# A graph-layer stack whose first tasks run in a new order: first weights, first nodes graph by graph, then the incidence product

## The chip, the cores and the metric

The kernel runs on the eight NeuronCores of one Trainium2 chip. Each core takes 16 of the 128 graphs and never talks to the others. TensorE (PE) multiplies matrices into eight PSUM banks; VectorE (DVE), ScalarE (ACT) and GpSimd (POOL) work on elements; SyncE (SP) issues the DMAs. The metric is the device time in microseconds of the slowest of the eight cores. Before the change it is 210.47 us, the median of three runs (210.45 to 210.73).

## The reference

There are 128 graphs of 128 nodes with 256 features, each with a weighted adjacency matrix. Four layers follow one another, each added to its input and normalised over the features. Cut to what matters:

```python
x = layernorm(x + relu(concat(x, adj @ x / rowsum(adj)) @ W0.T))        # layer 0
q, k = split(x @ Wqk); w = softmax(mask * (q . (adj @ (k * mask))) / 16)
x = layernorm(x + w * (x @ Wv))                                         # layer 1
H = (adj != 0)                                                          # incidence
D = 1 / (H @ adj[0]);  B = 1 / H.sum(axis=1)
conv = lambda x, W, b: D * (H @ (B * (H.T @ (x @ W.T)))) + b
x = layernorm(x + conv(layernorm(relu(conv(x, W1, b1))), W2, b2) + x)   # layer 2
T = adj * exp(leaky_relu(...)); T = T / rowsum(T)
x = layernorm(x + relu(sum_k (T^k x) @ Wk[k] + bk[k]))                  # layer 3
```

Everything is float32. The incidence product of the text is the product of `H` with its column-scaled transpose, by which the kernel replaces the two steps of a hypergraph convolution by one "mixer" matrix for each graph.

## The kernel before, in words

A core works on 8 pairs of graphs, 0 to 7. A product that must be exact to float32 is made of three passes in a faster 4-byte format: each operand is split in a rounded high part (`..._hi`) and a low rest (`..._lo`), and `three` (lines 806 to 808) multiplies hi by hi, hi by lo and lo by hi. ACT makes the high part (a task called `round_...`), DVE or POOL the low part (`split_...`).

No scheduler runs on the chip. Five strings (`PE_ORDER`, `DVE_ORDER`, `ACT_ORDER`, `POOL_ORDER`, `SP_ORDER`) write out what each engine does, as `task:pair`, with `@n` for the PSUM bank. Each engine walks its own string; a task first waits on the semaphores of what it reads and of whoever used its buffer before, so a task that waits holds up all that stands behind it on its engine. Further strings (`UNIT_...`) say which task's result lies in which slot of SBUF.

The tasks of the start ("ramp") for pair 0 are these. `neighbors:0` multiplies the first nodes, turned (`xT`), by the second half of the first weights (`wb`): 12 matmuls of 256 columns, 6 for each graph. `self:0` does the same with the first half (`wa`). `aggregate:0` multiplies the adjacency by the result of `neighbors:0` (which `round_xwb` and `split_xwb` have split): 6 matmuls. `mixer:0` is the incidence product, 2 matmuls of 129 columns in plain float32 (4 in the trace, where a plain float32 matmul shows as two); it needs `count_edges`, `invert_count` and `scale_inc` on the adjacency. Already the first nodes are split in two halves, graph a and graph b (`round_first_a`, `split_first_a` and so on), but they come in one DMA of 256 KB.

Before any of it PE runs eight warm-up matmuls on the identity matrix `ident` (16 in the trace), which POOL builds first: it waits for semaphore `zeroed` to reach 11, after which the identity is complete. In the kernel before PE then goes through `mixer:0`, `neighbors:0`, `self:0`, `aggregate:0`, `neighbors:1`. SP loads in the order adjacency, first nodes, `wb`, `wa`.

Of the kernel before, what the change touches and what calls it, by code (L numbers as in the profile page):

```python
# [16 lines left out]
WARM_UPS = 8  # L17
# [6 lines left out]
    mixer:0@0 neighbors:0@1 self:0@2 aggregate:0@3 neighbors:1@4 neighbors:2@5 neighbors:3@6 aggregate:1@7 aggregate:2@0  # L24
    self:1@1 self:2@3 self:3@2 aggregate:3@4 mixer:1@5 mixer:2@6 mixer:3@7 neighbors:4@1 neighbors:5@0 neighbors:6@3
    aggregate:4@5 make_g:0@6 neighbors:7@1 flip_x1:0@7 aggregate:5@0 mixer:4@3 self:4@4 self:5@2 aggregate:6@5 mixer:5@6
    keys:0@1 flip_x1:1@7 make_scores:0@3 weigh:0@4 mixer:6@6 mixer:7@1 keys:1@3 flip_x1:2@7 self:6@4 self:7@6 weigh:1@0
    aggregate:7@2 flip_x1:3@3 keys:2@1 spread:1@5 values:0@7 keys:3@4 gather_w:1@0 weigh:2@2 flip_x1:4@5 values:1@3
    flip_x1:5@1 weigh:3@6 keys:4@0 make_bias:0@7 values:2@4 weigh:4@2 keys:5@5 make_mean:0@3 spread:3@1 weigh:5@0 values:3@7
    mix:0@6 mix:1@2 spread:5@5 values:4@3 gather_w:3@0 hidden_a:0@1 hidden_b:0@6 gather_w:5@5 hidden_b:1@2 flip_x1:6@0  # L30
    hidden_a:1@1 flip_h_b:0@4 flip_h_a:0@5 flip_x1:7@6 values:5@7 keys:6@3 keys:7@0 flip_h_b:1@1 weigh:6@2 flip_h_a:1@6
    mix:2@7 weigh:7@3 project:0@5 hidden_b:2@4 spread:7@0 mix:3@6 hidden_a:2@7 project:1@2 gather_w:7@3 convolve:0@1
    hidden_b:3@5 hidden_a:3@0 flip_h_b:2@6 mix:4@7 mix:5@4 flip_h_a:2@1 values:6@3 flip_h_b:3@2 values:7@0 convolve:1@5
    project:2@6 flip_x3:0@7 flip_h_a:3@3 hidden_a:4@4 hop_two_a:0@1 hidden_a:5@0 mix:6@5 hidden_b:4@2 hidden_b:5@6
    flip_x3:1@7 hidden_b:6@3 flip_h_a:4@4 flip_h_b:4@0 flip_h_b:5@5 hidden_a:6@2 hop_two_a:1@6 mix:7@7 convolve:2@4
    flip_h_a:5@0 hop_two_b:0@2 hidden_a:7@5 hop_two_b:1@3 flip_h_a:6@7 flip_h_b:6@4 hidden_b:7@0 project:3@5
    spread_scores:0@7 flip_h_b:7@4 project:4@0 flip_h_a:7@7 spread_scores:1@1 project:5@2 convolve:3@3 convolve:4@6
    project:6@5 project:7@4 convolve:5@0 gather_one_a:0@1 gather_one_a:1@7 gather_one_b:0@2 gather_one_b:1@3 convolve:6@6
# [272 lines left out]
def graph_layers(nc, nodes, nodes_t, w0, wqk, wv1, w1, w2, wk, wk_two, wv3, vectors_in, b1, b2, ab, bk, out):  # L311
# [12 lines left out]
    with ctx:  # L324
# [3 lines left out]
        def sem(name):  # L328
            return ctx.enter_context(nc.semaphore(name))
# [1318 lines left out]
```

## Time and profile before

| | |
|---|---|
| median of three runs | 210.47 us |
| the profiled execution, its own time | 210.57 us |
| its span on the slowest core (core 7) | 208.8 us |
| spans of the eight cores | 206.5 to 208.8 us |
| PE busy on core 7 | 195.8 us, 94% |
| DVE, ACT, POOL busy on core 7 | 160.4, 146.5, 146.8 us |
| read from HBM, written | 12.21 MB, 2.10 MB |

The span runs from the first to the last instruction of a core; 1.8 us of the time lie outside it. All times in rows are from the start of the core's own span. A row of the trace gives start, duration, engine, line, operation, output, inputs and the shape; behind it, in brackets, the idle time of the engine before it and what ended that. Durations of neighbouring matmuls overlap, so the rate at which PE works is read from the distance between two starts.

### The profile page before, as it was taken

What the parts mean: (1) busy time and instruction counts of PE and PEld (TensorE: products, weight loads), DVE (VectorE), ACT (ScalarE), POOL (GpSimd) and SP (SyncE); (2) the same over time, 40 slices, a digit from 0 to 9 for tenths busy, and PEclk for the clock granted to TensorE, in tenths of its full rate; (3) what the DMA queues carried; (4) which work ended last, traced back from release to release, by engine and by line L of the source; (5) the groups of instructions that cost most, each with busy time, mean ns of one, the idle gap of its engine ahead of it and who ended that gap; (6) DMA issues with size and microseconds to landing.
All of it is one profiled execution on the core that took longest, in us unless ns stands there. A gap on an engine that the chain in (4) does not pass through costs nothing.

```text
span 208.8 us, 4768 instructions; the slowest of 8 cores (206.5 to 208.8 us)
## 1 busy us (share of the span) xinstructions
PE 195.8 (94%) x1505; PEld 188.9 (90%) x1505; DVE 160.4 (77%) x527; ACT 146.5 (70%) x322; POOL 146.8 (70%) x259
## 2 busy tenths in 40 slices
PE   4599999999999999999999999999999999999940
PEld 4599999999999988999899889999999999999930
DVE  1527467887558599985899789986599995998994
ACT  5438989999992798755883984385339977757522
POOL 5268999999999989169584930287957494765783
PEclk9999999999999999999999999999999999999995
DMA  4899984768200000000000000001000023011004
GB/s 129 235 284 291 240 212 109 214 138 245 81 25 5 0 2 3 0 0 3 2 2 3 0 0 0 5 0 39 16 0 3 0 82 99 27 55 50 23 27 151
DMA packets 10260, 14.61 MB, mean 70 GB/s; under 512 B 1398, under 2 KB 5884, under 8 KB 10236
## 3 DMA queue, kind: packets, MB, share of 16 engines
q1 hardware_dynamic: 10236, 14.31, 24.2%
q8 instruction: 12, 0.20, 0.4%
q14 instruction: 12, 0.10, 0.2%
HBM read 12.21 MB, written 2.10 MB: 69 GB/s over the span
## 4 chain that ended last, share of the span: by engine, by line
PE 91%; DVE 5%; POOL 1%; issue 1%; ACT 1%; POOLq 0%
PE bank L806 24%; PE bank L808 23%; PE bank L807 23%; PE bank L927 4%; PE bank L968 3%; PE bank L826 3%; PE bank L987 3%; PE bank L958 2%; PE bank L791 2%; PE bank L1037 1%; PE bank L836 1%; DVE y_out L1536 1%; DVE stats L1373 1%; DVE y_out L1546 0%; DVE y_out L1553 0%
## 5 line engine op out<-in xcount | busy, mean ns | idle before, releaser
L806 PE MATMUL bank<-w_hi,units_split 128*128 128x256 f32 (+1 forms) x160 | 51.5, 322 | 2.3 <-DVE w_lo L1320 2.3
L808 PE MATMUL bank<-w_hi,units_split 128*128 128x256 f32 (+1 forms) x160 | 49.8, 311 | 0.0
L807 PE MATMUL bank<-w_lo,units_split 128*128 128x256 f32 (+1 forms) x160 | 49.7, 311 | 0.0
L806 PEld LDWEIGHTS bank<-w_hi,units_split 128*128 128x128 f32 x160 | 31.3, 196 | 3.6 <-DVE w_lo L1320 2.6
L808 PEld LDWEIGHTS bank<-w_hi,units_split 128*128 128x128 f32 x160 | 31.2, 195 | 1.5
L807 PEld LDWEIGHTS bank<-w_lo,units_split 128*128 128x128 f32 x160 | 31.3, 196 | 1.0
L737 POOL TENSOR_TENSOR rstd<-variance_eps,minus_half 128x2 f32<-128x2 f32 x39 | 27.3, 700 | 3.1
L1148 ACT ACTIVATE units_middle<-units_middle,offset,rstd 128x256 f32<-128x256 f32 x48 | 26.0, 594 | 3.2 <-POOL offset L740 3.0
L1358 DVE TENSOR_TENSOR units_split<-bank,units_split 128x512 fp32r<-128x512 f32 x32 | 21.7, 684 | 7.1 <-ACT units_split L1138 6.7
L1373 DVE BATCH_NORM_STATS2 stats<-units_middle 128x6 f32<-128x256 f32 x48 | 17.4, 410 | 2.7 <-POOL units_middle L761 2.7
L806 PE MATMUL bank<-wk_hi,units_split 128*128 128x256 f32 x64 | 18.4, 288 | 0.0
L807 PE MATMUL bank<-wk_lo,units_split 128*128 128x256 f32 x64 | 18.0, 282 | 0.0
L808 PE MATMUL bank<-wk_hi,units_split 128*128 128x256 f32 x64 | 18.0, 281 | 0.0
L1172 ACT ACTIVATE units_split<-units_middle 128x512 fp32r<-128x512 f32 x16 | 10.1, 631 | 7.9 <-DVE units_middle L1485 5.6
L713 POOL TENSOR_TENSOR units_split<-units_middle,units_split 128x512 fp32r<-128x512 f32 x8 | 10.4, 1304 | 7.3 <-ACT units_split L1172 7.2
L691 POOL TENSOR_TENSOR units_split_half<-units_narrow,units_split_half 128x256 fp32r<-128x256 f32 x8 | 5.9, 738 | 13.1 <-ACT units_split_half L1172 13.1
L806 PE MATMUL bank<-units_split,units_split_half 128*128 128x256 f32 x48 | 14.3, 299 | 0.2 <-POOL units_split L713 0.2
L767 POOL TENSOR_TENSOR units_middle<-units_middle,b_all 128x512 f32<-128x512 f32 x8 | 10.2, 1289 | 5.8 <-ACT units_middle L1228 5.8
L735 POOL TENSOR_TENSOR mean_minus<-moments,minus_one 128x2 f32<-128x2 f32 x31 | 6.5, 211 | 10.7 <-DVE moments L1381 10.5
L1138 ACT ACTIVATE units_split<-bank 128x512 fp32r<-128x512 f32 x16 | 9.5, 597 | 6.4 <-PE bank L968 3.8
L808 PE MATMUL bank<-units_split,units_split_half 128*128 128x256 f32 x48 | 13.7, 285 | 0.0
L807 PE MATMUL bank<-units_split,units_split_half 128*128 128x256 f32 x48 | 13.7, 284 | 0.0
(177 smaller groups left out, 668.2 us busy)
## 6 DMA issues: line engine op xcount, KB each, us to landing
xT_in<-in_nodes_t SPq DMA_DIRECT2D x8, 256.0 KB, 7.0
x_in<-in_nodes SPq DMA_DIRECT2D x8, 256.0 KB, 4.1
out<-y_out SPq DMA_DIRECT2D x7, 256.0 KB, 2.0
adjT_in<-in_nodes_t SPq DMA_DIRECT2D x8, 128.0 KB, 6.7
adj_in<-in_nodes_t SPq DMA_DIRECT2D x8, 128.0 KB, 6.7
masks_in<-in_nodes SPq DMA_DIRECT2D x8, 128.0 KB, 5.8
adj_c<-in_nodes_t SPq DMA_DIRECT2D x8, 128.0 KB, 3.5
units_wide<-in_w SPq DMA_DIRECT2D x2, 512.0 KB, 4.4
```

The source lines that it names most:

```text
L713: pool.tensor_tensor(flat(of(hop_lo, t)), flat(of(hop_whole, t)), flat(of(hop_hi, t)).bitcast(F32), ALU.subtract)\
L737: last = pool.tensor_tensor(rstd[:, norm, t.pair], variance_eps[:, norm, t.pair], minus_half[:], ALU.pow)
L767: pool.tensor_tensor(of(x2_twice, t), of(x2_twice, t), b2_all[:].unsqueeze(1).broadcast_to([P, PAIR, F]), ALU.add)\
L806: pe.matmul(dst, rows[0], columns[0], start=start, stop=False)
L807: pe.matmul(dst, rows[0], columns[1], start=False, stop=False)
L808: return pe.matmul(dst, rows[1], columns[0], start=False, stop=stop)
L927: last = pe.matmul(bank[:, b * N:(b + 1) * N], of(keysT, t)[:, c, b], whole[:, c, b], start=c == 0, stop=c == FC - 1)
L1138: act.activation(as_row(of(dst, t)), bank_of(source, t)[:, 0:width], ACT.Copy)\
L1148: last = act.activation(x, x, ACT.Identity, bias=offset[:, norm, t.pair, b:b + 1], scale=rstd[:, norm, t.pair, b:b + 1])
L1172: act.activation(flat(of(hi, t)), flat(of(full, t)), ACT.Copy).then_inc(S[task], 1)
L1358: dve.tensor_tensor(as_row(of(lo, t)), bank_of(source, t)[:, 0:width], as_row(of(hi, t)).bitcast(F32), ALU.subtract)\
L1373: last = dve.bn_stats(stats[:, norm, t.pair, b], of(NORMED[norm], t)[:, b])
```

## The change

Six things change. The loads at the start go `wb`, first nodes of graph a, first nodes of graph b, adjacency, `wa`: the first nodes come in two DMAs (`load_first_a`, `load_first_b`, 128 KB each, in rows of 512 bytes where the whole load has rows of 2 KB). ACT and DVE split in the same order. PE does `neighbors:0` first, then `mixer:0`, `aggregate:0`, `self:0`. The warm-ups are ten, not eight, and read a tile of zeros (`warm`) that POOL writes first of all, so that they don't wait for the identity. A new task `keep_warm:0` puts six more such matmuls between `neighbors:0` and `mixer:0`. `make_bias:0` (one matmul, once in the kernel) moves up from late in the program to the place behind `self:0`. And all the strings are written anew to the end of the program.

```diff
-WARM_UPS = 8
+WARM_UPS = 10
+KEEP_WARM = (6,)
...
+            def graph_of(ap, b):
+                return ap.rearrange("p (c b n) -> p c b n", c=FC, b=PAIR)[:, :, b]
+
+            def load_first(b, task):
+                def go(t):
+                    sp.dma_start(graph_of(xT_in(t), b), graph_of(nodes_t[t.pair][:, XT:XT + FC * PAIR * N], b)).then_inc(LOADED[task], 16)
+                return go
...
         @block.gpsimd
         def _(pool):
+            pool.memset(warm[:], 0.0).then_inc(warm_zeroed, 1)
             pool.memset(ident[:, :], 0.0).then_inc(zeroed, 1)
...
+            pe.wait_ge(warm_zeroed, 1)
+
+            for _ in range(WARM_UPS):
+                pe.matmul(banks[0][:, 0:P], warm[:], warm[:], start=True, stop=True)
+
             pe.wait_ge(zeroed, 11)
 
-            for _ in range(WARM_UPS):
-                pe.matmul(banks[0][:, 0:P], ident[:, :], ident[:, :], start=True, stop=True)
+            def keep_warm(t):
+
+                for _ in range(KEEP_WARM[t.pair]):
+                    pe.matmul(bank_of("keep_warm", t)[:, 0:P], warm[:], warm[:], start=True, stop=True)
...
             def round_first(b, task):
                 def go(t):
-                    landed(act, xT_loaded, t)
+                    act.wait_ge(LOADED[("load_first_a", "load_first_b")[b]], 16)
```

In the order of PE at the head of the program, before (`ident` is the identity; the inputs of lines 806 to 808 are `wb` and the first nodes, those of line 958 the incidence):

```order
L791 MATMUL bank0<-ident 128x128 x8
L958 MATMUL bank0<-units_inc,units_narrow 128x129 x2
L806 MATMUL bank1<-w0_hi,units_split 128x256
L807 MATMUL bank1<-w0_lo,units_split 128x256
L808 MATMUL bank1<-w0_hi,units_split 128x256
```

The same place in the changed kernel (line 805 are the warm-ups, 827 to 829 the three passes of `neighbors:0`, of which the first three and the last two stand here, 812 `keep_warm:0`, 979 the incidence product):

```order
L805 MATMUL bank0<-warm 128x128 x10
L827 MATMUL bank0<-w0_hi,units_split 128x256
L828 MATMUL bank0<-w0_lo,units_split 128x256
L829 MATMUL bank0<-w0_hi,units_split 128x256
...
L828 MATMUL bank0<-w0_lo,units_split 128x256
L829 MATMUL bank0<-w0_hi,units_split 128x256
L812 MATMUL bank1<-warm 128x128 x6
L979 MATMUL bank1<-units_inc,units_narrow 128x129 x2
```

The incidence product has moved behind the twelve matmuls of `neighbors:0`, with six matmuls on zeros ahead of it.

In the order of ACT at the head of the program, before:

```order
L1131 ACTIVATE units_split_half<-adjT_in 128x256
L1213 ACTIVATE units_inc<-adjT_in 128x2
L1215 ACTIVATE units_inc<-units_narrow,edge_inv 128x128 x2
L1125 ACTIVATE units_split<-xT_in 128x2x128 x2
L1222 ACTIVATE units_narrow<-bank0 128x256
L1172 ACTIVATE units_split_half<-units_narrow 128x256
L1097 ACTIVATE w0_hi<-units_middle 128x512 x2
L1119 ACTIVATE units_split<-xT_in 128x512
L1138 ACTIVATE units_split<-bank1 128x512
```

And now (1118 is `round_wb`, then `round_wa`; 1148 the halves of the first nodes; 1161 `round_xwb:0`; 1236 and 1238 `scale_inc:0`; 1245 `copy_mixer:0`; 1134 `round_bias:0`):

```order
L1118 ACTIVATE w0_hi<-units_middle 128x512
L1148 ACTIVATE units_split<-xT_in 128x2x128 x2
L1154 ACTIVATE units_split_half<-adjT_in 128x256
L1161 ACTIVATE units_split<-bank0 128x512
L1236 ACTIVATE units_inc<-adjT_in 128x2
L1238 ACTIVATE units_inc<-units_narrow,edge_inv 128x128 x2
L1118 ACTIVATE w0_hi<-units_middle 128x512
L1245 ACTIVATE units_narrow<-bank1 128x256
L1140 ACTIVATE units_split<-xT_in 128x512
L1195 ACTIVATE units_split_half<-units_narrow 128x256
L1134 ACTIVATE bias_rows<-bk_in 3x256 x2
```

The rounding of `wb` stood behind the copy of the mixer, and so behind PE's first product; it is now ACT's first work. The scaling of the incidence stands behind the rounding of what `neighbors:0` gives.

## Rows read from the trace of the kernel before

**Rows 1.** The head of the page, slowest core.
```profile
span 208.8 us, 4768 instructions; the slowest of 8 cores (206.5 to 208.8 us)
```
**Rows 2.** Spans and mean granted clock of three of the eight cores.
```profile
core 0: 207.8 us, clock 0.977
core 3: 206.5 us, clock 0.990
core 7: 208.8 us, clock 0.987
```
**Rows 3.** PE on core 7, timeline of the start: start us, us, engine, line, operation.
```profile
2.69 3.79 PE L791 MATMUL bank<-ident 128*128 128x128 f32 x16 [2.69 <-POOL ident L649]
6.27 1.07 PE L958 MATMUL bank<-units_inc,units_narrow 128*128 128x129 f32 x4
9.61 0.58 PE L806 MATMUL bank<-w_hi,units_split 128*128 128x256 f32 x1 [2.27 <-DVE w_lo L1320]
9.99 0.41 PE L807 MATMUL bank<-w_lo,units_split 128*128 128x256 f32 x1
...
15.32 0.41 PE L808 MATMUL bank<-units_split,units_split_half 128*128 128x256 f32 x1
...
15.93 0.29 PE L806 MATMUL bank<-w_hi,units_split 128*128 128x256 f32 x1
```
**Rows 4.** PE on core 3, the first matmul of `neighbors:1`.
```profile
13.53 0.28 PE L806 MATMUL bank<-w_hi,units_split 128*128 128x256 f32 x1
```
**Rows 5.** PE on core 0: clock falls, clock is back, first matmul of `neighbors:1`.
```profile
10.66 0.42 PE L808 MATMUL bank<-w_hi,units_split 128*128 128x256 f32 x1
...
14.07 0.28 PE L806 MATMUL bank<-units_split,units_split_half 128*128 128x256 f32 x1
...
14.79 0.28 PE L806 MATMUL bank<-w_hi,units_split 128*128 128x256 f32 x1
```
**Rows 6.** Core 0, busy times in one window; PEclk is the granted clock.
```profile
12.00:14.00 2.00, 2.00 (x11) 2.00 (x11) 1.17 (x5) 1.40 (x3) 1.50 (x2) 0.50 0.87 225
```
**Rows 7.** Core 7, first work of SP and POOL in the timeline.
```profile
0.73 0.38 SPq L558 DMA_DIRECT2D adjT_in<-in_nodes_t  x1
1.16 0.42 SPq L554 DMA_DIRECT2D xT_in<-in_nodes_t  x1
1.63 0.89 SPq L610 DMA_DIRECT2D units_middle<-in_w  x2
```
```profile
0.72 0.20 POOL L636 MEMSET ident<- 128x128 f32 x1 [0.29 <-POOLq L1641]
```
**Rows 8.** DMA of first nodes, then `wb`, on core 7: KB, us from issue to landing.
```profile
xT_in<-in_nodes_t SPq DMA_DIRECT2D x1, 256.0 KB, 2.6
units_middle<-in_w SPq DMA_DIRECT2D x1, 256.0 KB, 3.6
```
**Rows 9.** The same two on core 0.
```profile
xT_in<-in_nodes_t SPq DMA_DIRECT2D x1, 256.0 KB, 5.3
units_middle<-in_w SPq DMA_DIRECT2D x1, 256.0 KB, 5.6
```
**Rows 10.** ACT and DVE on core 7, timeline of the start.
```profile
4.03 0.68 ACT L1215 ACTIVATE units_inc<-units_narrow,edge_inv 128x128 f32<-128x128 f32 x2
4.62 0.71 ACT L1125 ACTIVATE units_split<-xT_in 128x256 fp32r<-128x256 f32 x2
...
8.11 1.13 ACT L1097 ACTIVATE w_hi<-units_middle 128x512 fp32r<-128x512 f32 x2
8.76 0.79 DVE L1320 TENSOR_TENSOR w_lo<-units_middle,w_hi 128x512 fp32r<-128x512 f32 x1 [0.42 <-ACT w_hi L1097]
...
12.57 0.60 ACT L1138 ACTIVATE units_split<-bank 128x512 fp32r<-128x512 f32 x1 [2.20 <-PE bank L808]
```
**Rows 11.** The group of `split_bias:0` on core 7.
```profile
L1340 DVE TENSOR_TENSOR bias_rows<-bk_in,bias_rows 3x256 fp32r<-3x256 f32 x1 | 1.0, 982 | 0.0
```
**Rows 12.** Core 7, busy times from 20 to 60 us: PE, PEld, DVE, ACT, POOL.
```profile
20.00:60.00 40.00, 40.00 (x335) 39.62 (x334) 26.45 (x113) 38.86 (x98) 37.36 (x58) 1.00 0.63 170
```

More of the change, by code:

```diff
@@ L23 @@
 PE_ORDER = """
[L24 to L38, printed above, removed]
@@ L134 @@
-UNIT_SPLIT = """
-    xT:0@0 xT:1@1 xwb:0@2 xT:2@3 xT:3@4 xwb:1@5 xwb:2@6 xwb:3@7 xT:4@8 xT:5@9 xT:6@10 xwb:4@11 xT:7@0 xwb:5@2 xwb:6@5
-    xwb:7@6 x1T:0@1 x1T:1@3 x1T:2@4 x1T:3@7 x1T:4@11 x1T:5@2 zT:0@8 zT:1@9 x1T:6@5 hT_b:0@10 hT_a:0@0 x1T:7@6 hT_b:1@1
-    hT_a:1@3 zT:2@4 projected_parts:0@7 zT:3@11 projected_parts:1@8 hT_b:2@9 zT:4@2 hT_a:2@0 zT:5@10 hT_b:3@4 x3T:0@1
-    hT_a:3@3 projected_parts:2@7 zT:6@11 x3T:1@5 hT_a:4@6 hT_b:4@8 hT_b:5@0 zT:7@9 hT_a:5@2 hT_a:6@10 hT_b:6@11 hT_b:7@7
-    projected_parts:3@9 hT_a:7@3 projected_parts:4@4 projected_parts:5@6 projected_parts:6@8 projected_parts:7@0 x3T:2@2
-    hop:0@9 x3T:3@4 x3T:4@10 hop:1@11 x3T:5@3 hop:2@7 hop:3@6 hop:4@8 x3T:6@0 x3T:7@1 hop:5@9 hop:6@5 hop:7@11"""
+    neighbors:0@0 keep_warm:0@1 mixer:0@1 aggregate:0@2 self:0@3 make_bias:0@4 neighbors:1@5 self:1@6 neighbors:2@7 neighbors:3@0
@@ new lines @@
+    aggregate:1@1 aggregate:2@4 mixer:1@2 mixer:2@3 aggregate:3@5 self:2@7 self:3@0 mixer:3@1 neighbors:4@6 neighbors:5@4
+    make_g:0@2 flip_x1:0@7 neighbors:6@3 neighbors:7@1 values:0@6 keys:0@4 aggregate:4@2 flip_x1:1@7 mixer:4@5 mixer:5@3
+    mixer:6@0 make_scores:0@1 self:4@2 mixer:7@7 keys:1@5 weigh:0@4 weigh:1@1 aggregate:5@3 self:5@0 spread:1@7 flip_x1:2@5
+    self:6@2 aggregate:6@4 self:7@1 keys:2@3 flip_x1:3@0 aggregate:7@7 weigh:2@5 gather_w:1@4 values:1@2 keys:3@3
+    flip_x1:4@7 values:2@0 flip_x1:5@4 weigh:3@5 values:3@6 keys:4@1 keys:5@2 weigh:4@3 spread:3@7 make_mean:0@5 weigh:5@4
@@ L160 @@
+    hop_whole:6@4 hop_whole:7@5"""
 UNIT_NARROW = """
[L161 to L163 removed]
+    incT:0@0 mixer:0@1 incT:1@2 incT:2@3 adj_masked:0@4 incT:3@5 incT:4@6 adj_masked:1@7 mixer:1@8 mixer:2@9 mixer:3@10
@@ L164 @@
+    incT:5@11 incT:6@0 adj_masked:2@2 adj_masked:3@3 incT:7@5 mixer:4@6 mixer:5@11 mixer:6@0 mixer:7@5 adj_masked:4@4
+    adj_masked:5@7 adj_masked:6@2 adj_masked:7@3 edge:0@4 edge:1@7 edge:2@1 edge:3@8 edge:4@9 edge:5@2 edge:6@3 edge:7@10"""
 UNIT_INC = """
@@ L797, in take @@
             def take(t, task):
-                if BEFORE[task, t.pair]:
+                if BEFORE[task, t.pair] and BEFORE[task, t.pair][0] != "keep_warm":
                     user, pair = BEFORE[task, t.pair]
@@ L1079, in zero_graph @@
                 return go
-            run(PE_ORDER, dict({"self": self_product}, zero_a=zero_graph(0, "zero_a"), zero_b=zero_graph(1, "zero_b"), make_g=make_g, make_mean=make_mean, make_scores=make_scores,
+            run(PE_ORDER, dict({"keep_warm": keep_warm, "self": self_product}, zero_a=zero_graph(0, "zero_a"), zero_b=zero_graph(1, "zero_b"), make_g=make_g, make_mean=make_mean, make_scores=make_scores,
                 neighbors=neighbors, aggregate=aggregate,
```

216 lines of the change are left out of this document (115 added, 101 removed).

## The prediction, made before the changed kernel ran

> **What bounds the kernel now.** I first read the head of the page and the list of cores. The slowest core sets the time, and it spans 208.8 us [rows 1]; core 3 ends 2.3 us sooner though all have the same work [rows 2]. So something at the start or the end differs from core to core. Next I read PE's own timeline of the start. On core 7 PE idles until the identity is ready (2.69 us), runs the warm-ups to 6.5, the incidence product to about 7.3, idles 2.27 us until the low part of `wb` is made, and starts `neighbors:0` at 9.61 [rows 3]. From 20 to 60 us it is busy 40.00 of 40.00 us [rows 12], and the tail is not touched in substance by the change. PE is the bound behind the ramp, so what counts is when it gets through the ramp.
>
> I take as milestone the first matmul of `neighbors:1`, which is PE's fifth task. It starts at 15.93 us on core 7 [rows 3], 13.53 on core 3 [rows 4], 14.79 on core 0 [rows 5]. Subtracted from the spans 208.8, 206.5 and 207.8 [rows 2] this leaves 192.9, 193.0 and 193.0 us. A microsecond won before the milestone has therefore reached the end whole, over a spread of 2.4 us. That is what carries the forecast.
>
> The cores differ there by the clock. Between 9.99 and 15.32 us core 7 starts 25 matmuls, 0.213 us apart [rows 3]; that distance on core 0 goes with a granted clock of 0.50, which is 1.2 GHz [rows 5, 6]. From 15.53 on core 7 starts one every 0.12 us, at 2.4 GHz (the row of 15.32 and that of 15.93, four passes later, stand on the two sides of the change [rows 3]). Core 0 worked at the full clock at 9.60, fell back at about 10.6 after an idle gap of 2.27 us like that of core 7, and was fast again at 14.07 [rows 5]. Core 3, with its milestone at 13.53, never fell back. `neighbors:0`, `self:0` and half of `aggregate:0` ran slow on core 7, 27 matmuls: 27 x 0.093 = 2.5 us.
>
> The Trainium skill ("TensorE: Matmul & The Clock Gate", "What's actually happening") holds that the ramp penalty is under 1% of a typical span and that one shouldn't fit to a count of slow matmuls, since it varies from run to run. By the first half the clock could give back at most 2.1 us here. The trace doesn't agree with the size: 2.5 us is 1.2% of this span. It agrees with the second half: the same program shows none on core 3 and 27 on core 7.
>
> **The warm-ups.** They start when POOL's first tile is written. That memset starts at 0.72 and takes 0.20 [rows 7], so I put PE's start at 0.95 in place of 2.69. The 16 of before took 3.79 us, 0.237 each [rows 3]; 20 take 4.74 at the low clock, ending at 5.7, and 2.4 at the full clock. The extra two cost nothing where PE would wait for data anyway.
>
> **The first nodes and `wb`.** `wb` is now SP's first load: issue 0.73 [rows 7], 256 KB. The nearest rows are the first nodes of before, 2.6 us on core 7 and 5.3 on core 0 with 128 KB ahead of them [rows 8, 9]; I take 3.3 us as its landing on a core like 7 and 4.5 on one like 0. Graph a is issued at 1.16 with the same 384 KB up to its end as the first nodes had: it lands at 3.8 (core 7) to 6.5 us (core 0). Graph b is third. The third load of before landed 3.6 and 5.6 us after 1.63, at 5.2 and 7.2, with 640 KB up to its end where now there are 512 KB. I take these as they are. ACT and DVE need 0.35 and, at half of the 0.79 for `wb`, 0.4 us for a graph; for `wb` 0.6 and 0.79 [rows 10]. So `neighbors:0` is ready for graph a at 5.2 (core 7) or 7.3 (core 0), for graph b at 6.0 or 8.0. On core 7 it starts straight behind the warm-ups at 5.7 and ends at E = 8.3, if the clock is still low (12 x 0.213 = 2.6), or at 7.2. On core 0 it ends at E = 9.3 (low clock, 6 x 0.213 behind 8.0) or 8.7.
>
> **From E to the milestone.** ACT does `round_xwb:0` (0.60) and `scale_inc:0` (the small copy of 0.1 to 0.2 and 0.68), 1.6 us with the hand-offs [rows 10]; meanwhile PE does `keep_warm:0`, 12 passes. At the full clock these take half of 12 x 0.237, 1.4 us, and are hidden; at the low one 2.8 us, and then they are 1.2 us late. Then `mixer:0` (4 passes took 0.87 at the low clock [rows 3], so 0.44), `aggregate:0` 6 x 0.12 = 0.7, `self:0` 12 x 0.12 = 1.45: together E + 4.2. `wa` is rounded behind `scale_inc:0`, at E + 2.2, and split at E + 2.9, in time for `self:0` at E + 2.8.
>
> Then comes a wait that wasn't there. `make_bias:0` stands behind `self:0` and needs `split_bias:0`. On ACT `round_bias:0` comes behind `round_wa`, `copy_mixer:0` (0.4), `round_xT:1` (0.6) and `round_mixer:0` (0.4), done at about E + 4.1; the DVE step takes 0.98 us [rows 11], so PE is released at about E + 5.0. Everything behind it on PE, `neighbors:1` first, waits 0.8 us. The matmul itself is only moved. The milestone is E + 5.0.
>
> On a core like 7 that gives 13.3 at the latest, 2.6 us sooner. On a core like 0 it gives 13.7 to 14.3 and, if the idle stretches between the end of the warm-ups (5.7) and graph b (8.0) let the clock fall for a while, up to 15. The slowest of eight cores counts, and with loads that land like those of core 0 on several of them one will have some of the fallen clock too. I take 14.2 for it: 15.93 - 14.2 = 1.7 us off the span, 207.1.
>
> **Behind the milestone.** The matmuls are the same ones, and I cost their new sequence at nothing. What hides it is PE's queue of independent products. If that cover is gone, ACT decides: it is busy 38.86 of 40 us from 20 to 60 [rows 12], so PE can only run 1.7 us earlier there if ACT has saved as much before. Its waits were there: 2.20 us behind `neighbors:0` alone [rows 10]. Below nothing is possible too, since a better sequence can't make a PE faster that never idles: the gain from it is bounded by zero in that stretch, the loss by the 1.7 us themselves.
>
> The profiled execution took 210.57 us with a span of 208.8, and 207.1 makes 208.9; that execution lies 0.1 over the median, so on the scale of the median the forecast is **208.8 us**.
>
> **The rivals.** *All loads land early.* With `wb` ahead and smaller pieces every core may look like core 7: milestone 13.3 at most, and 12.9 with a warm clock; span 205.9 to 206.2, time about 207.6. For it speaks that only the order, not the amount, is at hand; against it the 5.3 us of core 0 for its second load.
>
> *ACT is the floor from 20 to 60.* Then part of the gain comes back as waits of PE behind ACT between 20 and 60 us. Up to the milestone ACT has done about as much as before (bias more, one node tile less), so the loss is between 0.4 us and all 1.7; I take 1.1, which makes 209.9. For it speaks 97% busy; against it that core 3 passed the milestone 2.4 us ahead of core 7 and lost nothing of that up to its end [rows 2, 4].
>
> *Slower: a slow clock stretches the new work on the path.* On a core whose graph b lands late PE idles between 5.7 and 8 us. If the clock is low at E and stays low, `keep_warm:0` takes 2.8, the mixer 0.87, `aggregate:0` 1.28, `self:0` 2.56: E + 7.5, with E = 9.3 a milestone of 16.8 (the bias row is long made by then), 0.9 us later than now: 210.57 + 0.9 = 211.4. It decides from the point where the milestone on one core passes 15.93, that is, where the clock is not back within about 4 us of E. For it speaks core 7, slow for 5.7 us from 9.61 on; against it that the warm-ups now keep PE busy for 4.7 us without a gap and `keep_warm:0` closes the next. The half loads could do the same by themselves if rows of 512 bytes took twice as long; no load of before shows that.
>
> The Trainium skill ("DMA: Bandwidth & Descriptors", "Specifications") puts the least size for full rate at 512 bytes, which these rows just reach; by that rule this last way is shut. No run here shows it yet.
>
> **How the numbers follow.** The forecast has 0.45, early loads 0.22, ACT 0.20, the slow clock 0.13. A difference under 0.2% (0.4 us) can't be told from none. The first two are faster; ACT splits 0.13 faster, 0.06 same, 0.01 slower; the clock 0.02 same, 0.11 slower. Sum: faster 0.80, same 0.08, slower 0.12. The range reaches from 207.2, early loads on all cores and little else, to 210.4, where the rest of the slow clock is left out.
>
> **What would show it.** Right: warm-ups starting near 0.95; `neighbors:0` starting at 5.7 to 7.3 on every core; `mixer:0` within 1.7 us of the end of `neighbors:0`; a wait of PE for `bias_rows` of about 0.8 us; the milestone at 13 to 14.5 and 193 us from there to the end on each core. Wrong: span minus milestone growing beyond 193.5 (ACT, or the new sequence), PE waits for ACT or POOL between 15 and 60 us, or a distance of 0.21 us between matmuls beyond 12 us. The forecast falls as a whole if the first half lands later than 8 us.

## The result, and the profile after

The changed kernel is slower by 1.1%. It took 213.55 us (median of four runs, 212.47 to 233.52) where the kernel before took 210.6 us beside it (210.45 to 211.11). The ratio is 1.0114, 95% interval 1.0079 to 1.015; runs in which one half of the chip is disturbed, like that of 233.52, count in no ratio of this text. The forecast was 208.8 us with a range up to 210.4. The profiled execution took 213.19 us. The head of its page and the list of cores (span, mean granted clock), to be laid beside [rows 1] and [rows 2]:

```profile
span 211.4 us, 4799 instructions; the slowest of 8 cores (207.9 to 211.4 us)
```
```profile
core 0: 210.2 us, clock 0.989
...
core 3: 208.4 us, clock 0.987
...
core 6: 211.4 us, clock 0.970
```

Core 3, the best of before, is 1.9 us longer though its clock is nearly as good; core 6 is the slowest now and has the lowest clock. To separate the two, I take milestone and rest as the prediction did, on all eight cores: the start of `neighbors:1`, and the span less that.

| kernel | milestones, us | rest, us |
|---|---|---|
| before | 13.53 to 15.93, mean 14.7 | 192.9 to 193.1 |
| after | 12.52 to 14.0 on seven cores, 16.18 on core 6, mean 13.6 | 195.1 to 195.9 on six cores, 197.0 and 197.5 on cores 2 and 0 |

So the start was won on seven cores, and the rest, which was to stay at 193.0, grew on every core: from 192.9 to 195.1 where it is shortest, which is 2.2 us, and by up to 4.5 us on core 0. PE of core 3 in the timeline of the start (to be laid beside [rows 3] and [rows 4]):

```profile
7.42 1.50 PE L812 MATMUL bank<-warm 128*128 128x128 f32 x12
8.94 0.71 PE L979 MATMUL bank<-units_inc,units_narrow 128*128 128x129 f32 x4
...
12.29 0.38 PE L1052 MATMUL bank<-bias_rows,bias_pick 128*128 128x256 f32 x1 [0.29 <-DVE bias_rows L1363]
12.52 0.28 PE L827 MATMUL bank<-w_hi,units_split 128*128 128x256 f32 x1
```

`neighbors:0` ends at 7.4, the fillers take 1.50 us at the full clock, and the wait for the bias row is there (0.29 us before the matmul of line 1052). The same engine on core 6:

```profile
8.24 0.58 PE L827 MATMUL bank<-w_hi,units_split 128*128 128x256 f32 x1 [1.50 <-DVE units_split L1586]
8.62 0.41 PE L828 MATMUL bank<-w_lo,units_split 128*128 128x256 f32 x1
...
9.69 2.76 PE L812 MATMUL bank<-warm 128*128 128x128 f32 x12
12.24 1.07 PE L979 MATMUL bank<-units_inc,units_narrow 128*128 128x129 f32 x4
...
16.18 0.28 PE L827 MATMUL bank<-w_hi,units_split 128*128 128x256 f32 x1
```

This is the slow-clock rival of the prediction, row by row: graph b came late, PE idled 1.50 us in the middle of `neighbors:0`, and the clock was low afterwards (granted 0.50 from 8 to 14 us on this core). The passes stand 0.21 us apart, the twelve of the filler take 2.76 us instead of 1.50, the incidence product 1.07 instead of 0.71. What held it up stands in ACT's timeline of core 6:

```profile
7.31 0.42 ACT L1148 ACTIVATE units_split<-xT_in 128x256 fp32r<-128x256 f32 x1 [2.51 <-DMA xT_in<-in_nodes_t]
```

Where the rest lost, I read from busy times by stretch (columns: stretch, its length, busy time and count of PE, PEld, DVE, ACT and POOL, granted clock, DMA share, GB/s). Core 3 before:

```profile
160.00:180.00 20.00, 20.00 (x170) 19.96 (x169) 16.81 (x59) 15.81 (x40) 13.40 (x20) 1.00 0.17 54
180.00:195.00 15.00, 15.00 (x127) 14.87 (x125) 13.86 (x42) 10.10 (x23) 10.33 (x19) 1.00 0.10 37
```

and after:

```profile
160.00:180.00 20.00, 19.93 (x165) 19.45 (x164) 18.15 (x51) 15.66 (x39) 14.41 (x26) 1.00 0.14 47
180.00:195.00 15.00, 14.44 (x122) 14.26 (x121) 14.41 (x49) 9.77 (x24) 9.93 (x20) 1.00 0.12 46
```

The busy share of PE hardly tells it (19.93 of 20 us), its count does. From 160 to 195 us PE does 287 matmuls where it did 297, at a full clock; ten matmuls at 35 us / 297 are 1.2 us. That is the largest piece. DVE is busier there for fewer instructions: 18.15 us for 51 where it had 16.81 for 59. The one long wait of PE in this stretch, core 3:

```profile
181.78 0.27 PE L829 MATMUL bank<-wk_hi,units_split 128*128 128x256 f32 x1
182.62 0.36 PE L827 MATMUL bank<-w_two_hi,units_split 128*128 128x258 f32 x1 [0.56 <-DVE units_split L1381]
```

PE waits for a low part that DVE makes late (`split_x3T:6`). DVE is late because of this, DVE and POOL of core 3 in one timeline:

```profile
177.76 1.29 POOL L727 TENSOR_TENSOR units_split<-units_middle,units_split 128x512 fp32r<-128x512 f32 x1 [1.26 <-ACT units_split L1195]
177.84 1.76 DVE L1569 SCALAR_TENSOR_TENSOR y_out<-y_out,units_middle 128x512 f32<-128x512 f32 x1
179.01 1.19 POOL L718 TENSOR_TENSOR units_narrow<-units_narrow,adj_c 128x256 f32<-128x256 f32 x1
```

and in the kernel before:

```profile
176.08 0.69 DVE L1546 SCALAR_TENSOR_TENSOR y_out<-y_out,units_middle 128x512 f32<-128x512 f32 x1
176.12 1.25 POOL L708 TENSOR_TENSOR units_split_half<-units_narrow,units_split_half 128x256 fp32r<-128x256 f32 x1 [0.53 <-ACT units_split_half L1267]
```

The step of line 1569 (1546 before) is the last of `sum_out`; it adds the output of the layer and its input, both in SBUF. Its shortest time is 0.69 us, two of the seven in the new order take 1.8 us (pairs 0 and 2, at 165.51 and 177.84), on every core. In the order of before none of them takes more than 0.98; that of pair 3 takes 0.94 there and 0.69 now. The times fit one engine waiting for the other from inside its instruction. POOL began at 177.76 and held until 179.05; DVE, which began 0.08 later, ended at 179.60, 0.55 us behind that; POOL's next step began at 179.01 and ended at 180.20, 0.60 behind DVE. Before the change DVE began 0.04 us ahead of POOL, kept its 0.69, and POOL was the one that took 1.25 us (0.74 is its usual time for that form). So for pair 2 the new order turns a collision round: the wait moves from POOL, whose lateness costs PE nothing here (20.00 of 20.00 us busy), to DVE, for which PE waits. For pair 0 DVE began 0.48 us ahead of POOL's step before the change and nothing took much longer (161.80, 0.69 us; 162.28, 1.35 us on core 3); now POOL begins 0.03 us ahead of it and DVE takes 1.82.

The Trainium skill ("SBUF — State Buffer", "SBUF: two separate sides") calls the pair of SBUF ports that DVE and GpSimd share an exclusive lock, for which a DVE operation with two SBUF inputs and a GpSimd operation that reads SBUF compete: whichever starts first keeps it for its whole instruction and the other blocks. The trace agrees with it, in both directions (1.76 and 1.25 us above).

### The profile page after: what moved, and what is told of

It reads as the page before. It is cut to its first block, busy times and chain, and to the rows that moved or that the text cites. A ratio compares the mean times of both kernels' runs of the same rounds, so it can differ in the third digit from the quotient of the medians.

```text
span 211.4 us, 4799 instructions; the slowest of 8 cores (207.9 to 211.4 us)
## 1 busy us (share of the span) xinstructions
PE 199.2 (94%) x1521; PEld 190.8 (90%) x1521; DVE 164.2 (78%) x527; ACT 145.0 (69%) x322; POOL 146.9 (69%) x260
## 4 chain that ended last, share of the span: by engine, by line
PE 79%; DVE 13%; DMA 3%; issue 2%; ACT 1%; SPq 0%; POOLq 0%; POOL 0%; DVEq 0%; ACTq 0%
PE bank L827 20%; PE bank L829 20%; PE bank L828 20%; PE bank L989 3%; PE bank L948 3%; PE bank L1008 3%; PE bank L847 3%; DMA xT_in<-in_nodes_t 3%; DVE y_out L1567 2%; DVE y_out L1569 2%; PE bank L979 2%; DVE y_out L1559 1%; DVE units_middle L1547 1%; DVE stats L1396 1%; PE bank L812 1%
## 5 line engine op out<-in xcount | busy, mean ns | idle before, releaser
L827 PE MATMUL bank<-w_hi,units_split 128*128 128x256 f32 (+1 forms) x160 | 50.8, 318 | 2.3 <-DVE units_split L1586 2.3
L829 PE MATMUL bank<-w_hi,units_split 128*128 128x256 f32 (+1 forms) x160 | 49.1, 307 | 0.0
L828 PE MATMUL bank<-w_lo,units_split 128*128 128x256 f32 (+1 forms) x160 | 48.9, 306 | 0.0
L827 PEld LDWEIGHTS bank<-w_hi,units_split 128*128 128x128 f32 x160 | 30.5, 190 | 4.0 <-DVE units_split L1586 1.7
L829 PEld LDWEIGHTS bank<-w_hi,units_split 128*128 128x128 f32 x160 | 30.3, 190 | 1.4
L828 PEld LDWEIGHTS bank<-w_lo,units_split 128*128 128x128 f32 x160 | 30.6, 191 | 1.0
L827 PE MATMUL bank<-units_split,units_split_half 128*128 128x256 f32 x48 | 14.7, 305 | 0.3 <-POOL units_split L727 0.2
L727 POOL TENSOR_TENSOR units_split<-units_middle,units_split 128x512 fp32r<-128x512 f32 x8 | 10.3, 1291 | 5.4 <-ACT units_split L1195 5.4
L829 PE MATMUL bank<-units_split,units_split_half 128*128 128x256 f32 x48 | 13.8, 287 | 0.0
L828 PE MATMUL bank<-units_split,units_split_half 128*128 128x256 f32 x48 | 13.8, 287 | 0.0
L695 POOL TENSOR_TENSOR units_split<-xT_in,units_split 128x512 fp32r<-128x512 f32 x7 | 9.0, 1296 | 5.6 <-ACT units_split L1140 5.4
L705 POOL TENSOR_TENSOR units_split<-units_middle,units_split 128x512 fp32r<-128x512 f32 x8 | 10.3, 1288 | 3.2 <-ACT units_split L1195 3.2
```

The source lines that it names most:

```text
L695: pool.tensor_tensor(flat3(of(xT_lo, t)), xT_in(t), flat3(of(xT_hi, t)).bitcast(F32), ALU.subtract).then_inc(S["split_xT"], 1)
L705: pool.tensor_tensor(flat(of(lo, t)), flat(of(full, t)), flat(of(hi, t)).bitcast(F32), ALU.subtract).then_inc(S[task], 1)
L727: pool.tensor_tensor(flat(of(hop_lo, t)), flat(of(hop_whole, t)), flat(of(hop_hi, t)).bitcast(F32), ALU.subtract)\
L827: pe.matmul(dst, rows[0], columns[0], start=start, stop=False)
L828: pe.matmul(dst, rows[0], columns[1], start=False, stop=False)
L829: return pe.matmul(dst, rows[1], columns[0], start=False, stop=stop)
```

## The experiments

**Theory 1**: the new sequences behind the start cost about 2 us by themselves, and the new start is worth what its milestones say. **Theory 2**: the new start gives part of its gain back behind the milestone, whatever the sequences, because data or other engines can't follow. I took the start and the strings apart.

### The new start with the old sequences (ramp_only)

The changed kernel's code with the strings of before, whose heads alone are rewritten (`-` is before, as in the next section):

```diff
-    mixer:0@0 neighbors:0@1 self:0@2 aggregate:0@3 neighbors:1@4
+    neighbors:0@1 keep_warm:0@0 mixer:0@0 aggregate:0@3 self:0@2 neighbors:1@4
```

> The whole new start (loads, splits, zero-tile warm-ups, six filler matmuls, new order of the first tasks) with every string behind it as in the kernel before; the bias product stays late. Theory 1, the rewritten sequences behind the start cost about 2.2 us and the start itself is a gain: first matmul of neighbors:1 at 12.5 to 14 us on most cores and up to 16 on one with a slow clock, and from there to the end 193.0 us on every core, so 208 to 210.5 us. Theory 2, an early start is given back because ACT, POOL and the loads can't follow: the same milestone, but 194.5 us or more from there to the end, so 211 to 213 us.

Measured: 211.17 us (210.01 to 211.94), ratio 1.0014 [0.9991, 1.0037]. Milestones 12.56 to 13.8 on seven cores and 14.98 on one, but the rest is 194.5 to 194.65 on seven and 195.7 on one. Nothing is won. Core 7, PE's waits in its timeline from 12 to 60 us, and the POOL steps that end them:

```profile
12.57 0.36 PE L827 MATMUL bank<-w_hi,units_split 128*128 128x256 f32 x1 [0.23 <-POOL units_split L695]
16.87 0.36 PE L827 MATMUL bank<-w_hi,units_split 128*128 128x256 f32 x1 [0.97 <-POOL units_split L695]
```
```profile
11.13 1.29 POOL L695 TENSOR_TENSOR units_split<-xT_in,units_split 128x512 fp32r<-128x512 f32 x1 [3.28 <-ACT units_split L1140]
...
15.43 1.30 POOL L695 TENSOR_TENSOR units_split<-xT_in,units_split 128x512 fp32r<-128x512 f32 x1
```

PE runs into the low parts of the nodes of later pairs, which POOL makes; the second wait, 0.97 us, is most of the 1.6 us by which the rest has grown. It comes at a fixed distance: on core 7 PE goes on 4.30 us behind the milestone (12.57), and on core 5, whose milestone is the latest (14.98), at 19.28, again 4.30 behind it. The rows say why. The milestone itself is released by POOL's `split_xT:1`, here and on six other cores. That step waits for ACT's `round_xT:1`, which stands in ACT's string right behind `copy_mixer:0`, and this one waits for PE's incidence product, which now comes after `neighbors:0` (core 7):

```profile
10.15 0.38 ACT L1245 ACTIVATE units_narrow<-bank 128x256 f32<-128x256 f32 x1 [0.28 <-PE bank L979]
10.43 0.62 ACT L1140 ACTIVATE units_split<-xT_in 128x512 fp32r<-128x512 f32 x1
```

From the milestone on POOL works almost without a pause (7.84 of 8.00 us from 12 to 20), so it hands over `split_xT:3` at the same distance however late the milestone is. Before the change POOL was ahead:

```profile
10.63 1.29 POOL L681 TENSOR_TENSOR units_split<-xT_in,units_split 128x512 fp32r<-128x512 f32 x1
```

That is core 3 of before: `split_xT:1` ends 1.6 us ahead of the milestone (13.53), where now it ends 0.15 ahead (12.42 and 12.57), and PE never waits for POOL there. So the loss isn't the price of an early milestone. It comes with the new order of the first tasks, by which POOL idles 3.28 us for its first later nodes and then is only just ahead of PE, and it is as large on a late core as on an early one. This is read from the rows of one execution; no run rounds `xT:1` ahead of the copy of the mixer.

### The old start with the new sequences (orders_only)

The kernel before, with all strings of the changed one behind its old heads.

```diff
-    mixer:0@0 neighbors:0@1 self:0@2 aggregate:0@3 neighbors:1@4 neighbors:2@5 ...
+    mixer:0@1 neighbors:0@0 self:0@3 aggregate:0@2 make_bias:0@4 neighbors:1@5 self:1@6 ...
```

> The start as in the kernel before (one load for the first nodes, eight warm-ups on the identity, incidence product first) and every string behind it as in the changed kernel. Theory 1, the sequences cost by themselves: from the first matmul of neighbors:1 to the end 195 us in place of 193.0, about 212.6 us. Theory 2, the early start is given back: 193 us from there, about 210.5 us.

Measured: 214.37 us (213.46 to 214.57), ratio 1.0168 [1.0135, 1.0202]. Rest 194.8 to 196.0, mostly 195.0: the new sequences cost 2.0 us with the old start as well. The time is 1.8 us above what was expected because PE's passes were slow long enough for milestones up to 17.23 (core 3, 39 slow passes). The collision is there in DVE's timeline of core 3, for the same pairs:

```profile
170.03 1.80 DVE L1546 SCALAR_TENSOR_TENSOR y_out<-y_out,units_middle 128x512 f32<-128x512 f32 x1
...
182.35 1.75 DVE L1546 SCALAR_TENSOR_TENSOR y_out<-y_out,units_middle 128x512 f32<-128x512 f32 x1
```

It depends on the strings, then, not on when the program starts: everything behind moves as one block.

### No fillers (no_keep)

```diff
-KEEP_WARM = (6,)
+KEEP_WARM = (0,)
```

> The changed kernel without the six filler matmuls. Theory 1 (at the low clock the filler is on the path, 2.8 us long where 1.6 us were free): the worst core's milestone falls by about 1.2 us, the others stay, and the time falls by 0.5 to 1.2 us, to about 212.5. Rival (the filler saves the clock): more cores slow behind neighbors:0, milestone 1 us later on some, 214 us or more.

Measured: 213.2 us (212.83 to 213.53), ratio 1.0127 [1.0095, 1.0158], against 1.0114 with the fillers. Milestones 12.43 to 15.39: the best are no earlier, and on four cores instead of one 15 to 22 passes stand 0.21 us apart. Neither expectation is met: the time doesn't fall by 0.5 us, and it doesn't reach 214. In this place the fillers keep the clock up on some cores, but neither cost nor save anything that the slowest core shows (211.4 us of span on average over the runs, 211.2 with them).

### The warm-ups alone (warm_only)

```diff
-                pe.matmul(banks[0][:, 0:P], ident[:, :], ident[:, :], start=True, stop=True)
+                pe.matmul(banks[0][:, 0:P], warm[:], warm[:], start=True, stop=True)
```

with ten of them, in the kernel before.

> The kernel before, with ten warm-ups from a tile of zeros that POOL writes first. Theory 1 (clock luck is what separates cores, and the idle 2.3 us before neighbors:0 stays): neighbors:0 still at 9.6 us, milestones 13.5 to 16 as before, 210.2 to 210.7 us. Rival (starting the warm-ups 1.7 us earlier brings every core to the full clock): milestones 13.5 on all, 208.3 us.

Measured: 210.48 us (209.97 to 211.13), ratio 0.9988 [0.9972, 1.0004]. Milestones 13.31 to 15.4, rest 192.9 to 193.2. With the old order of the first tasks the old constant holds, and every core still had 15 to 25 slow passes (0.40 us or more each in the rows, 0.28 at the full clock). The time is as expected; `neighbors:0` doesn't stay at 9.6 us, it starts at 8.1 to 9.2.

### POOL's part earlier (ramp_pool), and the first nodes in one load (ramp_whole)

In ramp_only, to take away the wait for POOL; then, in that kernel, one load of 256 KB for the two of 128 KB:

```diff
-    split_adjT:0 split_xT:1 floor_degree:0 split_xT:2 split_mixer:0 mask_adj:0 split_xT:3 ...
+    split_adjT:0 split_xT:1 floor_degree:0 split_xT:2 split_xT:3 split_mixer:0 mask_adj:0 ...
```
```diff
-    load_wb:0 load_first_a:0 load_first_b:0 load_adjT:0 load_wa:0 ...
+    load_wb:0 load_xT:0 load_adjT:0 load_wa:0 ...
```

> The run with the new start and the old strings behind it, with POOL splitting the nodes of pair 3 before it splits the mixer and masks the adjacency of pair 0. Theory 1 (the 1.6 us lost there behind the milestone are this one wait of PE for POOL's split of the nodes): 193.1 to 193.5 us from the first matmul of neighbors:1 to the end, about 209.6 us and below the kernel before. Theory 2 (an early start is given back wherever the queue lies): another wait comes up, 194.3 us or more, 210.8 us.

> As the run before it, with the first nodes of pair 0 loaded whole (256 KB, rows of 2 KB) in place of graph by graph (rows of 512 bytes). If the half loads are slow by their short rows: both halves are there sooner, neighbors:0 ends 0.3 to 1 us earlier, 0.3 us or more off the time. If not: neighbors:0 starts up to 1 us later on cores whose loads land late and ends at the same time, within 0.3 us.

Measured: 211.85 us, ratio 1.0037 [1.0009, 1.0064], and 211.54 us, ratio 1.0025 [0.9999, 1.005]. The rest doesn't go under 194.5 in either; in ramp_whole it is 194.5 to 194.7 on all cores, for milestones from 12.08 to 14.44. All waits of PE on core 7 of ramp_pool from 14 to 60 us:

```profile
14.21 0.36 PE L827 MATMUL bank<-w_hi,units_split 128*128 128x256 f32 x1 [0.31 <-POOL units_split L695]
19.21 0.36 PE L827 MATMUL bank<-units_split,units_split_half 128*128 128x256 f32 x1 [0.23 <-POOL units_split_half L699]
27.58 0.36 PE L827 MATMUL bank<-w_hi,units_split 128*128 128x256 f32 x1 [0.32 <-POOL units_split L695]
```

The long wait is gone and smaller ones stand in its place, with the same rest. But all of them are for POOL: the milestone itself (14.21), then `split_adjT` and a later `split_xT`. In ramp_whole they stand on every core, 5.0 and 13.4 us behind the milestone. Theory 2, that another wait comes up, is borne out; that ACT or the loads stop PE directly isn't. Moving one of POOL's tasks only moves the place where PE catches up with POOL, which is busy 13.60 of the 14.00 us from 14 to 28 (core 7). The rows point to POOL's queue as a whole and its late start behind ACT; that isn't shown by a run, as none lightens the one or mends the other. Rows of 512 bytes in the half loads aren't what costs: the two intervals overlap, and the rest is the same.

### The collided step moved back (sum_later)

In the changed kernel, `sum_out:2`, `stats_out:2` and `moments_out:2` behind `split_x3T:7` on DVE:

```diff
-    ... sum_one:3 sum_out:2 stats_out:2 invert_rows:4 moments_out:2 sum_one:4 split_x3T:6 split_x3T:7 ...
+    ... sum_one:3 invert_rows:4 sum_one:4 split_x3T:6 split_x3T:7 sum_out:2 stats_out:2 moments_out:2 ...
```

> The changed kernel with DVE's sum_out, stats_out and moments_out of pair 2 behind its splits of x3T 6 and 7. Theory 1 (DVE's two-input sum starts together with POOL's split there, takes 1.76 us in place of 0.69, and PE waits 0.6 us for the split of x3T 6 behind it): this wait is gone, 194.5 us from the milestone to the end in place of 195.2. Rival (the wait has another cause): the wait stays and the rest keeps its 195.2 us.

Measured: 219.71 us, ratio 1.0401 [1.0366, 1.0435]. A failure as a test. `sum_out:2` also gives back a PSUM bank, and two of the new waits of PE (total, times, longest) say so:

```profile
PE bank L827 <- issue: 2.3, 1, 2.3
...
PE bank L827 <- DVE y_out L1569: 1.5, 1, 1.5
```

It tells nothing of the collision. A step that frees a bank can't be moved as if it only made data.

### The collision taken away where it is (psum_hit, psum_free)

The instruction stays in its place, with its size and its wait; only one operand comes from PSUM, from the bank that the step holds anyway. In psum_hit this is done for the pairs 0 and 2, the ones that collide, in psum_free for 1 and 3:

```diff
-                dve.scalar_tensor_tensor(flat(of(y_out, t)), flat(of(y_out, t)), 0.0, flat(of(x3, t)), ALU.max, ALU.add).then_inc(S["sum_out"], 1)
+                if t.pair in (0, 2):
+                    dve.scalar_tensor_tensor(flat(of(y_out, t)), bank_of("gather_zero", t)[:, :], 0.0, flat(of(y_out, t)), ALU.mult, ALU.add).then_inc(S["sum_out"], 1)
+                else:
...
```

Both kernels leave out the relu and the sum with the layer's input for the pairs that they change.

> The changed kernel, but the last step of sum_out for the pairs 0 and 2 adds y_out to zero times the product in the bank of gather_zero, instead of adding the third layer's input: one of its two operands then lies in PSUM, not in SBUF (the relu and the sum with the input are left out for these two pairs). These are the two of its seven shown runs of that step that took 1.8 us while POOL worked, not 0.69. Theory (DVE and POOL stretch each other when both read two operands from SBUF): the step takes about 0.7 us for the pairs 0 and 2, POOL's step of 1.19 us beside it takes 0.74, DVE is some 1.1 us earlier at split_x3T:6, PE's wait of 0.5 to 0.6 us there is gone, and the rest of the span behind the milestone falls by 0.4 to 0.8 us, from 195.2 to about 194.6; time about 212.8. Rival (DVE is late there by the mere length of its queue, or something behind makes up for it): the step is short, but the rest stays at 195.2 within 0.2.

> The same edit for the pairs 1 and 3, where the step took 0.69 us already (relu and the sum with the input are left out for these two). Theory: nothing changes, the step of 0 and 2 still takes 1.8 us, PE still waits 0.5 to 0.6 us for split_x3T:6, rest 195.2. Rival: if the sequence of DVE or the data decide, this kernel differs from the changed one as much as the other does.

Measured: psum_hit 211.61 us (211.06 to 212.86, 12 runs), ratio 1.0058 [1.0037, 1.0079]; psum_free 213.4 us (212.92 to 214.04), ratio 1.0139 [1.0113, 1.0166]. The intervals lie apart. Both kernels spend 2.4 us outside their span on average, where the kernels before and after the change spend 1.8, so against the changed kernel the spans count: the slowest core takes 209.4 us on average over the runs of psum_hit, 211.0 in psum_free and 211.2 in the changed kernel, which was measured apart from them. In the profiled executions the rest is 193.9 to 196.2, median 194.4, for psum_hit and 195.2 to 197.3, median 195.65, for psum_free: about 1.25 us, by the medians as by the shortest. The slowest core gains more, 1.6 us on average. DVE and POOL of core 3 in psum_hit:

```profile
178.01 1.30 POOL L727 TENSOR_TENSOR units_split<-units_middle,units_split 128x512 fp32r<-128x512 f32 x1 [1.39 <-ACT units_split L1195]
178.15 0.69 DVE L1570 SCALAR_TENSOR_TENSOR y_out<-bank,y_out 128x512 f32<-128x512 f32 x1
179.26 0.73 POOL L718 TENSOR_TENSOR units_narrow<-units_narrow,adj_c 128x256 f32<-128x256 f32 x1
```

and in psum_free, where nothing is changed at that place:

```profile
179.35 1.29 POOL L727 TENSOR_TENSOR units_split<-units_middle,units_split 128x512 fp32r<-128x512 f32 x1 [1.27 <-ACT units_split L1195]
179.44 1.75 DVE L1572 SCALAR_TENSOR_TENSOR y_out<-y_out,units_middle 128x512 f32<-128x512 f32 x1
180.60 1.19 POOL L718 TENSOR_TENSOR units_narrow<-units_narrow,adj_c 128x256 f32<-128x256 f32 x1
```

In psum_hit DVE starts as in the changed kernel while POOL's step runs, and both take their shortest times. The matmuls from 160 to 195 us, core 3 of psum_hit:

```profile
160.00:180.00 20.00, 20.00 (x172) 20.00 (x171) 17.90 (x62) 16.36 (x42) 13.56 (x26) 1.00 0.13 47
180.00:195.00 15.00, 15.00 (x129) 15.00 (x128) 14.25 (x44) 10.21 (x24) 10.21 (x19) 1.00 0.13 46
```

PE has no gap left there, 301 matmuls instead of 287. Both collisions together cost 1.25 us of the 2.2. The theory is confirmed, with a larger effect than the 0.4 to 0.8 expected: I had reckoned with PE's one wait behind pair 2 alone. How the 1.25 divide between the two pairs no run shows.

### Fillers where the gap is (fill_gap, twice, and fill_more)

The kernel before with its own strings, the ten warm-ups, and eight fillers (16 passes) in the gap of 2.27 us between the incidence product and `neighbors:0` [rows 3]:

```diff
-    mixer:0@0 neighbors:0@1 self:0@2
+    mixer:0@0 keep_warm:0@1 neighbors:0@1 self:0@2
```

> The kernel before with ten warm-ups from the tile of zeros and eight more such matmuls between mixer:0 and neighbors:0, where PE idled. Theory 1 (the low clock follows PE's idle time, and continuous work from 1.0 us on brings and keeps the full one): no matmul at 0.21 us distance from neighbors:0 on, milestone 12.5 to 13.5 us on every core, 193.0 us behind it, 208.0 to 208.5 us. Rival (the clock falls whatever is done, or zeros don't count as work): cores at the low clock from 9 to 13 us as before, 210.5 us.

> The kernel before with ten warm-ups on zeros and eight fillers between the incidence product and neighbors:0, once more, to narrow its interval: 0.996 to 0.997 of the kernel before (210.0 us), milestones 12.2 to 13.4. If the first result was luck: 1.000.

> The same with twelve fillers. They take up to 1.0 us more at the full clock (24 passes, some 2.9 us instead of 1.9), where the gap behind the incidence product was 2.27 us. Theory (a clock kept up, and whatever is won before about 13 us given back later): no slow clock behind neighbors:0, milestones 12.9 to 13.6, spans still 206 to 207.3, time as with eight, ratio 0.996. Rival (every pass ahead of neighbors:0 is on the path): 0.5 to 1 us slower than with eight fillers.

Measured on one chip: 210.01 us (209.06 to 211.61), ratio 0.9962 [0.9936, 0.9987]; on another: 208.46 us, ratio 0.9896 [0.9872, 0.9921], and with twelve fillers 208.65 us, ratio 0.9901 [0.9877, 0.9926]. This beats both kernels, by less than expected on the first chip (208.0 to 208.5) and by more than expected on the second (0.996). PE on core 5 of the second run, in its timeline:

```profile
0.98 4.64 PE L794 MATMUL bank<-warm 128*128 128x128 f32 x20 [0.98 <-POOL warm L638]
5.41 0.99 PE L967 MATMUL bank<-units_inc,units_narrow 128*128 128x129 f32 x4
6.24 1.95 PE L800 MATMUL bank<-warm 128*128 128x128 f32 x16
8.68 0.38 PE L815 MATMUL bank<-w_hi,units_split 128*128 128x256 f32 x1 [0.49 <-DVE w_lo L1329]
8.90 0.28 PE L816 MATMUL bank<-w_lo,units_split 128*128 128x256 f32 x1
9.01 0.29 PE L817 MATMUL bank<-w_hi,units_split 128*128 128x256 f32 x1
```

Of the 2.27 us of idling 0.49 are left, and the passes behind stand 0.12 us apart where core 7 of before had 0.213. No core of the three runs has a slow pass behind the fillers. In this profile all milestones lie between 12.42 and 13.19; before they went from 13.53 to 15.93. The slowest core spans 206.6 us, 2.2 less, of which the earlier warm-ups are a part. With twelve fillers the latest milestone is 0.6 later (12.0 to 13.83) and the slowest core spans the same within 0.3 us. The rest is 192.9 to 193.3 on 16 of the 24 cores of the three runs and 193.4 to 195.1 on the others. The two largest losses stand at the earliest milestones (195.1 at 12.18 in the first run, 194.9 at 12.0 in the run with twelve), but two cores with 12.3 and 12.42 lost nothing, so there is no fixed limit. On two cores of the first run 0.8 us of the loss is a late load of weights (cores 0 and 4, milestones 13.26 and 13.28, rest 193.9):

```profile
31.39 1.97 PE L845 MATMUL bank<-units_wide 128*128 128x256 f32 x8 [0.81 <-DMA units_wide<-in_wqk]
```

Why the first chip gave less isn't settled beyond that: the profiled execution there, the fastest of its twelve, spans 205.9 to 207.3 us with the same clock, but the twelve spread over 2.5 us, those of the second chip over 0.4.

## Why the prediction was wrong

- *The step that failed* is "I cost their new sequence at nothing", with its argument that the loss behind the milestone is bounded by the 1.7 us to be won. The rest grew by 2.2 us by its shortest values, and the loss isn't bounded by the gain: orders_only loses 2.0 with no new start. I had asked whether PE's cover (no idle time from 20 to 60 us) was large enough for the time won, and not what the new strings do to DVE and POOL a hundred microseconds later, where the cover of before is just as thin.
- Of these 2.2 us, 1.25 are the two DVE steps that POOL now holds up from 165 to 180 us, shown by psum_hit against psum_free. 0.9 to 1.0 stay open. Where they lie the rows of core 3 tell, if the usual distance to the next matmul (0.12 us for one of 256 columns) is taken off each: beyond it PE loses 1.7 us from the milestone to 60 us before the change and 2.9 after, 3.6 and 3.6 from 60 to 140, 0.3 and 1.5 from 160 to 195. So most of what is open is lost ahead of 60 us; no run shows by what. Cores 0 and 2 lost 2 us more than the best, core 0 with waits of 1.0 us in all for the low parts that POOL makes.
- The constant of 193.0 us was carried over to a start with another order of tasks, and there it doesn't hold. It held in warm_only and on most cores of the fill runs, which keep the old order; with the new start and the old strings it is 194.5 to 194.7 on 20 of the 24 cores of three kernels. Within each of them a microsecond won at the milestone still reaches the end whole; between two orders the milestone doesn't mean the same state of the other engines: before, POOL was 1.6 us ahead of PE at that point, and now it is PE's releaser. The prediction followed ACT and DVE up to the milestone and had no term for POOL. So the new start, 1.2 us earlier on average, is worth nothing (ramp_only, 1.0014), and that alone would have made the forecast wrong. The two losses don't add up in full: 1.6 for the start, 2.0 for the strings, 2.2 together.
- The start itself came as described on seven cores: warm-ups from 0.98 (0.95), `neighbors:0` at 5.3 to 6.2 (5.7 to 7.3), milestones 12.5 to 14.0 (13.3 to 14.3). The wait for the bias row was 0.3 to 0.4 us on five cores and isn't listed on the others, where 0.8 was forecast: `split_bias:0` took 0.57 us, not the 0.98 of [rows 11]. That the milestone still came 5.1 us behind the end of `neighbors:0` (cores 3 and 7), for the 5.0 of the sum, is in part luck: the wait was shorter, and the moved bias matmul itself, 0.2 us, had no term.
- The slow clock had 0.13 in my chances, with a milestone of 16.8; it came on core 6 with 16.18, 2.2 us behind the next latest milestone, and made core 6 the slowest by 1.2 us. It wasn't needed for the verdict: the next slowest core spans 210.2 us, with the clock up, and that is 1.4 over the slowest of before.
- ACT as the floor from 20 to 60 us isn't seen: ACT is busy 36.47 us there on core 3 (38.89 before), and PE's only wait for it behind the milestone is one of 0.2 us at 131 us; core 5 has one more, of 0.3.

## What to carry to other kernels

A constant read from one kernel ("so long from here to the end") belongs to its order of work; before it is used for another order, ask what each engine has done by that point. A rewritten order has to be read for DVE and POOL as well as for PE: where both run operations with two operands in SBUF, the one that started second waited for the other in these rows, and a shift of 0.12 us (DVE 0.04 ahead, then 0.08 behind, at pair 2) decided which. Where only some cores are slow at the start, look for the idle gap after which their clock falls, and fill that gap before anything is moved.

## What was not expected of the hardware

- Fillers on a tile of zeros hold the clock up as real products do: in fill_gap the passes of `neighbors:0` run at the full clock, where seven of the eight cores of before had 13 to 27 slow passes. Together with the earlier warm-ups that took 1.04% off the time on one chip and 0.38% on the other. The Trainium skill ("TensorE: Matmul & The Clock Gate", "What's actually happening") puts the ramp penalty under 1% of a typical span; here what was won by filling the gap lies on both sides of that.
- The clock in the profile doesn't always follow the pace of the passes: on core 7 of before it reads 1.00 from 9.6 to 15.5 us, while the passes stand 0.213 us apart as those of core 0 do at 0.50. The mean clock in the list of cores (0.987) hides it too; the distance between two starts shows it.
- An operand in PSUM in place of SBUF takes a DVE step out of the collision altogether: 0.69 us instead of 1.76, and POOL's neighbour 0.73 instead of 1.19.
- Seen from its record, a DVE or POOL instruction that waits in this way looks merely long. It stands in no list of waits, and the busy share of DVE rises (18.15 us from 160 to 180) while it does less.
